# Norm batches begun earlier with Newton steps on GpSimd, late maxima negated by VectorE, products three pairs behind, six places for the first loads

## What was changed

- `unit_area`, `unit_loaded`: the first two units of the first group are loaded into places 6 to 13 of `ahead` rather than into `area_a`, so six units can be loaded before one has been read.
- The maxima of the last 12 tiles of the first stage are negated by VectorE, each behind the multiplication of the tile after it, instead of by GpSimd.
- GpSimd begins batches 0 and 1 right behind the maxima that it still has; it does the Newton steps itself, with four instructions behind the power, instead of VectorE with three. VectorE sums batch 0 and 1 in the last units, later batches 36 weight tiles ahead of their use rather than 30. The sums of the accumulators (`combines`) for panels 2, 1, 0 stand behind the last unit.
- ScalarE's second `share_exp` moves behind the fourth Relu, and its early Sqrt, before the first Relu, moves to three Relus before the end.
- `lag` is 3 (then 2) pairs instead of 6, 5 and at the end down to 2; the first `shift` stands 2 weight tiles earlier, and each of its matmuls is cut into two of 64 columns of `band`.

The diff, without declarations of semaphores and two changed waits of TensorE:

```diff
...
-    return 6 if j < 17 else max(2, min(5, 5 - (j - 119) // 3))
+    return 3 if j < 119 else 2
...
 NEEDED_AT = [AT[NB - 1 - 4 * m, 1] for m in range(BATCHES)]
-SUMMED_AT = [None, 0] + [NEEDED_AT[m] - 30 for m in range(2, BATCHES)]
-POLISHED_AT = [None, 4] + [NEEDED_AT[m] - 24 for m in range(2, BATCHES)]
+SUMMED_AT = [None, None] + [NEEDED_AT[m] - 36 for m in range(2, BATCHES)]
 KEPT_AT = [10, 26] + [NEEDED_AT[m] - 12 for m in range(2, BATCHES)]
-SHIFTED_AT = [2, 16] + [NEEDED_AT[m] - 14 for m in range(2, BATCHES)]
+SHIFTED_AT = [0, 14] + [NEEDED_AT[m] - 14 for m in range(2, BATCHES)]
 SHIFT_STEP = 10
...
-LAST_UNITS = (GROUPS - 1) * UNITS * GT + GT
+LATE = (GROUPS - 1) * UNITS * GT + GT
+FIRST_TILES = GROUPS * UNITS * GT
...
+        def unit_area(g, q):
+            if g == 0 and q >= UNITS - 2:
+                at = 6 + GT * (UNITS - 1 - q)
+                return ahead[:, at:at + GT, :]
+            return area_a[:, :, unit_cols(q)]
+        def unit_loaded(g, q):
+            if q >= UNITS - 2:
+                return (a_loaded[q], g * 16) if g else (ahead_loaded[UNITS - 1 - q], 16)
+            return a_loaded[q], g * 16 + 16
         def panel(j):
...
                 for u, q in enumerate(reversed(range(UNITS))):
-                    if g:
+                    if g > 1 or g and q < UNITS - 2:
                         sp.wait_ge(unit_read, (g - 1) * UNITS + u + 1)
                         sp.wait_ge(scored, ((g - 1) * UNITS + u + 1) * GT)
-                    sp.dma_start(area_a[:, :, unit_cols(q)], adj_v[:, GROUPS - 1 - g, :, q * QC:(q + 1) * QC]).then_inc(a_loaded[q], 16)
+                    sp.dma_start(unit_area(g, q), adj_v[:, GROUPS - 1 - g, :, q * QC:(q + 1) * QC]).then_inc(unit_loaded(g, q)[0], 16)
             sp.wait_ge(y_split, GROUPS)
...
                 link(nc.gpsimd.tensor_tensor(y, agg[:, rows, :], small[:, 3, m * GT:(m + 1) * GT].unsqueeze(2).broadcast_to(spread), ALU.mult))
-                yield
                 link(nc.gpsimd.tensor_tensor(y, y, base[:, rows, :], ALU.add))
-                yield
                 nc.gpsimd.tensor_tensor(tmp_b[:, at, :], y, y, ALU.mult).then_inc(squared, 1)
-                yield
             def invert_root(m):
                 at = batch_at(m)
+                var, inv, half = (ln_of(m)[:, k, at] for k in range(1, 4))
                 pool.wait_ge(var_ready, m + 1)
-                nc.gpsimd.tensor_tensor(ln_of(m)[:, 2, at], ln_of(m)[:, 1, at], power[:, at], ALU.pow).then_inc(inv_ready, 1)
+                link(nc.gpsimd.tensor_tensor(inv, var, power[:, at], ALU.pow))
+                link(nc.gpsimd.tensor_tensor(half, var, inv, ALU.mult))
+                link(nc.gpsimd.tensor_tensor(half, half, inv, ALU.mult))
+                link(nc.gpsimd.tensor_scalar(half, half, -0.5, 1.5, ALU.mult, ALU.add))
+                link(nc.gpsimd.tensor_tensor(inv, inv, half, ALU.mult))
             def normalise(m):
                 at = batch_at(m)
-                pool.wait_ge(polished, m + 1)
                 nc.gpsimd.tensor_tensor(x1[:, batch_rows(m), :], tmp_a[:, at, :], ln_of(m)[:, 2, at].unsqueeze(2).broadcast_to([P, BT, D]),
...
                 link(nc.gpsimd.tensor_copy(hi, x1[:, rows, :]))
-                yield
                 link(nc.gpsimd.tensor_tensor(rest[:, :, :], x1[:, rows, :], hi, ALU.subtract))
-                yield
                 link(nc.gpsimd.tensor_copy(mid, rest[:, :, :]))
-                yield
                 nc.gpsimd.tensor_tensor(lo, rest[:, :, :], mid, ALU.subtract).then_inc(x1_parted, 1)
-                yield
             work = chain(*(split_y(g) for g in range(2, GROUPS)), add_biases())
-            first = begin_batch(0)
-            for n in range(GROUPS * UNITS * GT):
+            for n in range(LATE):
                 neg_max(n)
                 next(work, None)
-                if LAST_UNITS + 2 <= n < LAST_UNITS + 5:
-                    next(first)
-                if n == LAST_UNITS + 6:
-                    invert_root(0)
-                if n == LAST_UNITS + 8:
-                    normalise(0)
-                    split = split_x1(0)
-                if n >= LAST_UNITS + 9:
-                    next(split, None)
-            for _ in split:
+            for _ in work:
                 pass
-            for m in range(1, BATCHES):
-                for _ in begin_batch(m):
-                    pass
+            for m in range(2):
+                begin_batch(m)
+            for m in range(BATCHES):
+                if m >= 2:
+                    begin_batch(m)
                 invert_root(m)
                 normalise(m)
-                for _ in split_x1(m):
-                    pass
+                split_x1(m)
...
                 n = (g * UNITS + UNITS - 1 - q) * GT + t
-                act.wait_ge(max_ready, n + 1)
+                if n < LATE:
+                    act.wait_ge(max_ready, n + 1)
+                else:
+                    act.wait_ge(late_max_ready, n - LATE + 1)
                 nc.scalar.activation(scores[:, n % SC, :], scores[:, n % SC, :], ACT.Exp,
...
                         share_exp(0)
-            share_exp(1)
-            nc.scalar.activation(ln[:, 0, 4, :], power[:, :], ACT.Sqrt, scale=-1.0)
...
                 nc.scalar.activation(weights[:, n % RING, :], vb[n % 3], ACT.Relu, bias=floor[:, first:first + 1]).then_inc(w_made, 1)
+                if n == 3:
+                    share_exp(1)
                 for m in range(2):
                     if n == 2 * TAKE_AT[m] + 1:
                         save_sums(m)
+                if n == TOTAL - 3:
+                    nc.scalar.activation(ln[:, 0, 4, :], power[:, :], ACT.Sqrt, scale=-1.0)
             save_sums(2)
...
-            def unit(g, q, extra=iter(()), pace=1):
+            def late_max(n):
+                u, t = divmod(n, GT)
+                g, q = u // UNITS, UNITS - 1 - u % UNITS
+                dve.wait_ge(scored, n + 1)
+                nc.vector.tensor_scalar(negmax[:, g * GT + t, q:q + 1], top[:, n % SC:n % SC + 1], -1.0, None, ALU.mult).then_inc(late_max_ready, 1)
+            def unit(g, q, extra=iter(())):
                 u = g * UNITS + UNITS - 1 - q
-                dve.wait_ge(a_loaded[q], g * 16 + 16)
+                dve.wait_ge(*unit_loaded(g, q))
                 for t in range(GT):
                     n = u * GT + t
                     if n >= SC:
                         dve.wait_ge(exped, n - SC + 1)
                     dve.wait_ge(z_ready, n + 1)
-                    nc.vector.tensor_tensor_reduce(out=scores[:, n % SC, :], in0=area_a[:, t, unit_cols(q)], in1=zb[n % 2][:, :],
+                    nc.vector.tensor_tensor_reduce(out=scores[:, n % SC, :], in0=unit_area(g, q)[:, t, :], in1=zb[n % 2][:, :],
                                                    scale=1.0, scalar=-3.0e38, op0=ALU.mult, op1=ALU.max,
                                                    accum_out=top[:, n % SC:n % SC + 1]).then_inc(scored, 1)
-                    for _ in range(pace):
-                        next(extra, None)
+                    if n > LATE:
+                        late_max(n - 1)
+                    next(extra, None)
             def share_a(part):
                 w = SHARED[part]
                 n = w.stop - w.start
                 low = small[:, 0, w]
-                dve.wait_ge(max_ready, w.stop * UNITS)
+                dve.wait_ge(max_ready, min(w.stop * UNITS, LATE))
+                if part:
+                    dve.wait_ge(late_max_ready, FIRST_TILES - LATE)
                 yield nc.vector.tensor_reduce(low, negmax[:, w, :], AX, ALU.min)
...
-            def polish_batch(m):
-                dve.wait_ge(inv_ready, m + 1)
-                yield from paced(polish(m, batch_at(m), polished))
             def keep_x1(m):
...
             unit(g + 1, 3)
-            waiting = iter([None] * LAST_UNITS)
-            work = chain([None], combines([3]), islice(waiting, 3), sum_batch(0), waiting)
-            unit(g + 1, 2, extra=work)
-            unit(g + 1, 1, extra=work)
-            unit(g + 1, 0, extra=chain(combines([2]), polish_batch(0)), pace=3)
-            dve.wait_ge(max_ready, GROUPS * UNITS * GT)
-            for _ in paced(share_a(1)):
+            unit(g + 1, 2, extra=chain([None], combines([3])))
+            unit(g + 1, 1, extra=chain(sum_batch(0), sum_batch(1)))
+            unit(g + 1, 0)
+            late_max(FIRST_TILES - 1)
+            for _ in chain(paced(share_a(1)), combines([2, 1, 0])):
                 pass
-            jobs = [combines([1, 0])]
+            jobs = []
             for j, (k, m) in enumerate(PAIR_ORDER):
...
                 for b in range(BATCHES):
-                    if b and j == SUMMED_AT[b] // 2:
+                    if b >= 2 and j == SUMMED_AT[b] // 2:
                         jobs.append(sum_batch(b))
-                    if b and j == POLISHED_AT[b] // 2:
-                        jobs.append(polish_batch(b))
                     for i in range(len(fills(b))):
```

(16 more changed lines are left out.)

## The program it belongs to

```python
def _L0_gnn_ref(x, r, A, ...):            # N = 4096, D = 64
    aggregated = x @ W_obj + b_obj + A.T @ (x @ W_nobj + b_nobj) + r @ W_rel + b_rel
    sx, sr = x @ Wa_w[:d], r @ Wa_w[d:]
    attention = softmax((sx + sr.T + Wa_b) * A, axis=1)
    attn_agg = einsum('ij,ik->ik', attention, aggregated)   # row sum of attention times aggregated
    return x @ W_skip + b_skip + attn_agg

def _L1_gnn_ref(x, A, weight, bias):
    mask = (A != 0)
    rank = cumsum(mask, axis=1); deg = rank[:, -1:]
    k = minimum(deg, 100.0); pos = rank - (deg - k)
    w = mask * where(pos > 0, 0.5 ** (k - pos), 0.0)
    return w @ (x @ weight) + bias

x = layernorm(x + _L0_gnn_ref(x, rel, adj, ...))
x = layernorm(x + _L1_gnn_ref(x, adj, ...))
```

## The kernel as it stood

| what | before |
|---|---|
| median of three runs | 380.94 us (380.1 to 381.92) |
| profiled execution: time, span | 381.52 us, 379.7 us |
| PE, ACT, DVE, POOL busy | 335.5, 321.1, 292.9, 129.2 us |
| q1 (all matrix loads) | 138.00 MB, 92.5% of the span |
| L824 PE (counts) | x528 matmuls, 46.5 + 41.1 us |
| L840 PE (products) | x792 matmuls, 107.1 us |
| L495 ACT (Relu of the weights) | x264, 155.1 us busy, idle before it 16.7 us, of it 16.5 us behind L824 |
| L368 POOL (power -0.5, 128x4) | x8, 1655 ns each |

### Its profile

The page is one execution under the profiler, slowest core; times in us unless marked ns, Lnnn a source line. Parts: engine busy times, 40 slices in busy tenths (PEclk is TensorE's granted clock), DMA queues, the critical chain, the costliest instruction groups (busy, mean ns, idle before and its releaser), DMA issues.

```text
span 379.7 us, 12327 instructions
## 1 busy us (share of the span) xinstructions
PE 335.5 (88%) x4872; PEld 208.5 (55%) x4872; DVE 292.9 (77%) x556; ACT 321.1 (85%) x554; POOL 129.2 (34%) x275
## 2 busy tenths in 40 slices
PE   3989999998999997999678989898989989899970
PEld 3967877776777775777423444343434444344440
DVE  3788998998899897999766767676776767666365
ACT  1669998999899898899896989898999989899840
POOL 5715679111111111113536261607062433200042
PEclk9999999999999999999958999999999999999995
DMA  7998999999999999999999999999999999994013
GB/s 288 413 408 306 375 411 409 406 407 408 408 407 410 406 408 405 407 407 409 404 411 409 407 409 408 408 408 409 410 409 407 410 406 410 407 359 145 2 28 83
DMA packets 40744, 139.01 MB, mean 366 GB/s; under 512 B 6896, under 2 KB 7280, under 8 KB 40688
## 3 DMA queue, kind: packets, MB, share of 16 engines
q1 hardware_dynamic: 40400, 138.00, 92.5%
q10 hardware_dynamic: 288, 0.23, 0.2%
HBM read 137.17 MB, written 1.05 MB: 364 GB/s over the span
## 4 chain that ended last, share of the span: by engine, by line
PE 41%; issue 14%; DMA 13%; DVE 11%; ACT 11%; POOL 10%; SPq 0%; DVEq 0%; ACTq 0%; POOLq 0%
PE acc L806 14%; DMA area_a<-in_adj 12%; ACT area_z L495 9%; PE zb L796 9%; PE acc L840 6%; PE zb L824 6%; DVE scores L585 4%; PE zb L766 3%; POOL ln L368 3%; POOL rest L384 2%; DVE ahead L712 1%; POOL x_split L386 1%; PE zb L855 1%; POOL x_split L382 1%; DMA ahead<-in_xr_t 1%
## 5 line engine op out<-in xcount | busy, mean ns | idle before, releaser
L495 ACT ACTIVATE area_z<-zb,floor 128x512 uint16<-128x512 f32 x264 | 155.1, 732 | 16.7 <-PE zb L824 16.5
L454 ACT ACTIVATE scores<-scores,negmax 128x1024 f32<-128x1024 f32 x128 | 146.5, 1146 | 15.0 <-POOL negmax L347 14.3
L585 DVE CUSTOM_DVE_ANT_0 scores<-area_a,zb 128x1024 f32<-128x1024 f32 x128 | 149.1, 1217 | 11.6 <-PE zb L796 8.1
L806 PEld LDWEIGHTS acc<-parts,area_a 128*128 128x128 bf16 x3072 | 107.9, 98 | 38.1 <-issue 7.2
L806 PE MATMUL acc<-parts,area_a 128*128 128x64 bf16 x3072 | 112.9, 193 | 6.1 <-issue 5.6
L840 PE MATMUL acc<-area_z,parts 128*64 128x512 bf16 x792 | 107.1, 380 | 0.0
L796 PE MATMUL zb<-area_z 128*128 128x512 bf16 x256 | 76.6, 380 | 6.4 <-DMA area_a<-in_adj 3.6
L712 DVE COPY ahead<-area_z 1x1024 uint16<-1x1024 uint16 x64 | 50.1, 784 | 32.2 <-ACT area_z L495 32.1
L712 DVE COPY area_a<-area_z 1x1024 uint16<-1x1024 uint16 x64 | 49.4, 774 | 23.9 <-ACT area_z L495 23.6
L347 POOL TENSOR_SCALAR negmax<-top 128x1 f32<-128x1 f32 x128 | 26.8, 210 | 115.0 <-DVE top L585 114.9
L840 PEld LDWEIGHTS acc<-area_z,parts 128*64 128x64 bf16 x792 | 44.4, 109 | 33.2 <-issue 1.5
(11 more groups left out here) (88 smaller groups left out, 192.4 us busy)
## 6 DMA issues: line engine op xcount, KB each, us to landing
area_a<-in_adj SPq DMA_DIRECT2D x32, 2048.0 KB, 14.4
ahead<-in_adj_t SPq DMA_DIRECT2D x64, 512.0 KB, 15.7
area_a<-in_adj_t SPq DMA_DIRECT2D x64, 512.0 KB, 15.9
ahead<-in_xr_t SPq DMA_DIRECT2D x4, 512.0 KB, 5.7
out<-rows_kept SPq DMA_DIRECT2D x4, 256.0 KB, 2.6
ahead<-in_adj_t SPq DMA_DIRECT2D x4, 128.0 KB, 15.7
vecs<-in_vecs ACTq DMA_DIRECT2D x1, 161.0 KB, 3.0
w_all<-in_w SPq DMA_DIRECT2D x1, 97.0 KB, 2.8
```

Of the source, the lines that this page charges most:

```text
L454: nc.scalar.activation(scores[:, n % SC, :], scores[:, n % SC, :], ACT.Exp, bias=negmax[:, g * GT + t, q:q + 1], accum_out=sums[:, g * GT ...
L495: nc.scalar.activation(weights[:, n % RING, :], vb[n % 3], ACT.Relu, bias=floor[:, first:first + 1]).then_inc(w_made, 1)
L585: nc.vector.tensor_tensor_reduce(out=scores[:, n % SC, :], in0=area_a[:, t, unit_cols(q)], in1=zb[n % 2][:, :], scale=1.0, scalar=-3.0e38, ...
L806: last = mm(acc[q][:, b * D:(b + 1) * D], upper(area_a[:, t, unit_cols(q, b * P, P)]), parts[:, row + 1, k * D:(k + 1) * D], start=g == 0 ...
```

## Measured

New time over old: 0.9864, so faster.

The changed kernel takes 375.76 us (median of four runs, 375.02 to 376.31) against 380.52 us before: a ratio of 0.9864, 95% interval 0.984 to 0.9887, or 4.8 us less. The profiled execution has a span of 373.8 us, 5.9 us less than before.

A forecast was written before the change was run, and what follows sets the result against it. Loads mostly bound the first stage, TensorE's program order the second. Gains of 6, 3.5 and 1 us, less about 0.7 us for the Sqrt, were summed to 10 us: 371 us, 366 to 376 in 8 cases of 10.

The forecast's parts named there:

- it is not the loads, which end some 20 us before the products: Second stage: loads do not bind; TensorE's program order does, PE being busy nearly throughout and losing most at `shift`.
- The waits at the shift: Second stage: PE's 8.8 us of waits for GpSimd's split and VectorE's saving should go; 6 us counted, ScalarE being almost as full.
- The passage between the stages: Between stages: normalisation and Sqrt leave the chain, products begin three pairs in, partly filling PE's 3.5 us wait; 3.5 us counted.
- The hole in the loads: First stage: two slow 1 us windows lose 1.5 us; two more places shorten the hole; 1 us counted.
- The Sqrt near the end: End of the kernel: the moved Sqrt gives back about 0.7 us of the gain.
- The way to a slower end: GpSimd delivers batches 0 and 1 late, clock stays at half: some 14 us lost, 385 us; chance of slower 0.03.

## Review

### Why the prediction was half right

The main cause of the outcome: TensorE lost 7.7 us in six waits for the split of a norm batch, the batches now come early enough that no such wait is left, and the loads of the second stage, which ran 6 us ahead of their use, then became the limit and took back most of the gain. The numbers: with an eighth of each later load left out the changed kernel takes 367.0 us, and with the batches put back as well (summed 30 weight tiles ahead, their Newton steps on VectorE) 376.4 us, so early batches are worth 9.3 us; with full loads they are worth 1.9 us (377.7 against 375.8 us).

The prediction gave 371 us, 10 us less than before; it was 375.8 us, inside its range by 0.2 us, and half the gain. That the range held owes something to luck: the limit that set the time stood in no term of its sum.

- **In the second stage "it is not the loads, which end some 20 us before the products".** That the loads did not bind was true of the kernel before: with 12 of its panels loading 16 of 128 rows, 5.25 MB less, it took 380.2 us in one run, no less than its usual 379.5 to 381.7. The step that failed is its reason, that the loads end so long before the products and so leave room. The distance itself was 15.7 us (the last panel landed at 350.1 us, the last product ended at 365.8), and a panel is not first needed for the products. TensorE counts in it earlier, with a margin of 9.4 us in the median of pairs 60 to 120, and VectorE writes a carried row into it two to four pairs earlier still, and has to wait for the load to do so. Measured to that copy the margin was 6.1 us in the median. A sum of 10 us went beyond both, and the prediction did not ask which limit stood next behind the waits. After the change the margin is 0.09 us and VectorE waits 24.8 us for panels from 255 to 350 us, where it waited for none.
- **The waits at the shift: 6 us counted of 8.8.** The mechanism was right: the 7.7 us behind GpSimd are gone, and the pace went from 1.275 to 1.169 us a pair over pairs 24 to 60. The size by itself was set too low (9.3 us where loads do not bind), and its worth in this kernel far too high (1.9 us). The discount from 8.8 to 6 us, because ScalarE is almost as full as TensorE, was not borne out: where loads do not bind, each wait of 1.3 us cost 1.5 us. Moving only these sums ahead in the kernel before, by two constants, gave 376.5 us against 381.3: the rest of the change adds little that can be measured once the loads bind.
- **The passage between the stages: 3.5 us counted.** In the profiled execution the first Relu came 1.1 us later, not earlier. It follows VectorE's last multiplication of the first stage sooner than before, by 2.4 us against 3.7, but that multiplication ended 2.4 us later (189.97 against 187.57 us), and its time is not steady: in four other traces of kernels with the same first stage the first Relu starts at 190.9 to 191.7 us, before at 191.25. The last Relu of pair 24 ends at 223.4 to 224.2 us in the six traces with the new passage, and at 224.9 to 226.4 us in the three with the old one, so the lead there, 2.3 us between the two profiled executions, can be 0.8 to 3.1 us. With the later batches put back as before, the rest of the change still took 377.7 against 380.4 us. Of these 2.8 us some 1.1 us lie behind the last Relu in the traces (14.7 us from there to the end, 15.8 before); what of the remainder belongs to the passage, to the shorter lag and to the halved shift matmuls was not separated.
- **The hole in the loads: 1 us counted.** It moved from 29 to 39 us and stayed as deep (102 and 70 GB/s in two windows of 1 us). With the first units loaded into four places again, as before, the kernel took 375.2 us, no different from 375.8. The runs show nothing of the 1 us.
- **The Sqrt near the end: 0.7 us counted against.** Its table load stands on the chain with 1.28 us; as the stretch behind the last Relu is 1.4 us shorter all the same, no run shows what it costs by itself.
- **The way to a slower end**, late batches 0 and 1 with a clock kept low, did not come: between the stages the clock was at half for 3.4 us, against 10.2 us before.

Perfetto Trace Analysis of the Trainium skill (section Optimization Strategy) says that the most contended engine of a kernel can change over time. The trace agrees, with a change of regime in the middle of one loop: TensorE to pair 60 (busy 50.00 of 50 us from 205 to 255 us), the loads from there on.

```profile
205.00:255.00 50.00, 50.00 (x474) 24.02 (x470) 39.67 (x63) 50.00 (x87) 28.30 (x36) 1.00 1.03 408
255.00:300.00 45.00, 44.44 (x412) 23.19 (x409) 31.39 (x46) 43.94 (x75) 25.15 (x30) 1.00 1.03 408
```

These two windows of the kernel after also show why the page hides it: TensorE looks 99% busy in the second one too, and the transfers move 408 GB/s in both, as they did before the change. Only the waits tell the two regimes apart.

### What to carry to other kernels

Before counting the removal of a wait, find the resource with the next smallest margin, and measure the margin at the first instruction that touches the data, not at the one that uses most of it: here 6 us to a small copy, and not 16 us to the last product. The stream of loads moved 408 GB/s before and after, at a busy share of 1.03, and did not speed up for a faster consumer, whatever distance it had in hand; divide that distance by the gain per step to see how long the gain lasts (6.1 us at 0.106 us a pair are 58 pairs). To learn what a part of a change is worth, take it away once with the next limit in place and once with that limit lifted: 1.9 and 9.3 us here.

### What the runs showed of the hardware that was not expected

Transfers of 16 rows of 4 KB each were slow here and still counted as busy: with 12 such panels in the queue the transfers moved 157 to 185 GB/s from 220 to 235 us at a DMA share of 1.00 to 1.05, where panels of 128 rows move 408 GB/s at 1.03. The busy share did not tell bytes. Panels of 128 rows with 3.5 KB each kept 404 GB/s.

In the first stage TensorE stands still at regular distances with nothing to wait for that the profile shows. Its waits from 24 to 171 us, first before, then after:

```profile
PE acc L806 <- issue: 5.6, 11, 0.8
...
PE zb L796 <- issue: 1.0, 1, 1.0
```

```profile
PE acc L817 <- issue: 10.2, 19, 1.1
...
PE zb L807 <- issue: 0.7, 1, 0.7
```

Most follow each other at 6.0 to 6.4 us, in which TensorE starts about 250 instructions (104 matmuls and as many weight loads in a unit of some 5.1 us). Runtime: NRT & Kernel Launch of the Trainium skill (section Instruction fetch mechanics) says that instructions are fetched in blocks of 256 by a DMA queue, and that crossing a block is mostly hidden. The distance agrees: the trace has packets of 16384 bytes on an instruction queue at distances of 4.3 to 7.2 us, mostly 6.0 to 6.5, 24 of them in this window both before and after. That the waits are these crossings rests on the distance alone. If they are, "mostly hidden" does not hold here: 12 waits stand beside the 24 crossings before (6.6 us), and 20 after (10.9 us). Between 24 and 57 us there is one such wait before (0.8 us), in a stretch with the hole in the loads early on, and there are four after (3.0 us), where the loads run on; that the loads delay the fetches is a guess that no run tested. The counts also vary between traces: 15 to 22 waits in four others with the same first stage.
